# One product for both fp16 halves of the edge weights, and VectorE adds the halves, in the second edge pass of a graph network kernel

## The chip, the cores and the metric

The kernel runs on one core of one Trainium2 chip. The metric is the device time of one launch in microseconds (us). TensorE is PE here (its weight loads are PEld), VectorE is DVE, ScalarE is ACT, GpSimd is POOL, SyncE is SP.

## The reference, cut to what matters

Two layers of a graph transformer over 1250 nodes and 21250 edges, all in fp32. The change touches the edge part of the second layer, which is:

```python
kv_in = jnp.concatenate([h[src], edge_feat], axis=-1)
k = _mlp(kv_in, hk_W1, ...).reshape(-1, NH, HEAD)      # 16 heads of 32
v = _mlp(kv_in, hv_W1, ...).reshape(-1, NH, HEAD)
q = _mlp(h, hq_W1, ...).reshape(-1, NH, HEAD)
logits = jnp.sum(q[dst] * k, axis=-1) / sqrt(HEAD)
mx = segment_max(logits, dst)
ex = jnp.exp(logits - mx[dst])
den = segment_sum(ex, dst)
m = (ex / den[dst])[..., None] * v
out = segment_sum(m, dst)
```

`_mlp` is a product, a layer norm, a relu and a second product. The edges are sorted by `dst`.

## The kernel before, in words

The edges are cut into CH = 170 chunks of P = 125. `edge_pass` runs twice: mode "k" makes the logits, mode "v" (the second pass, `V` true) makes the values, weighs them with the exponentials, and sums them by node. The second pass computes per chunk c:

- `hidden`: the product of the edge features with W1, three fp16 products of 512 columns (lines 2029 to 2031) into the bank `peh`;
- `add` (line 1809, VectorE): the gathered node part is added, giving `ehs`;
- `deviation` (ACT), `invert` and `normalise` (lines 1825 and 1832, VectorE): the layer norm, giving `exh`;
- `flip_xh` (line 2039): four transposes; `relu` and `r_high` (ACT), `r_low` (line 1820, VectorE): relu, and its split in two fp16 parts;
- `product` (line 2049): twelve fp16 products of 512 columns into `pey`;
- `weigh` (line 1894, VectorE): times the weights of the edges, giving `ewv`; `wv_high` (line 1910) and `wv_low` (line 1915) split it into two fp16 parts `ewp`; `compare` (line 1905) makes the 0/1 matrix `eS` that says which edges of the chunk have the same destination;
- `total` on PE (lines 2074 and 2076): `eS` times both parts of `ewp` into the bank `peo`, 512 columns each, and `eS` times both parts of the weights `env.LP` (fp16, high and low) into the bank `ped`, 16 columns each, both summed there;
- `total` on ACT (lines 1986 and 1987): copies `peo` and the 16 columns of `ped` into a row of `etot`, which GpSimd scatters to memory (line 1793). GpSimd also gathers the node part of later chunks (line 1780).

All queues are written by hand: each engine has a function `step(j, u)` for c = 8j + u, in which its calls for several chunks stand in a fixed order, and runs them in that order. `chunks` runs the first 16 steps and the last ones unrolled and the others in a loop. The orders in the second pass are:

- PE, step c: hidden(c), flip_xh(c-2), product(c-4), total(c-6)
- VectorE, step c: add(c), ef_low(c+1), invert(c-1), weigh(c-5), compare(c-5), normalise(c-1), wv_high(c-5), r_low(c-3), wv_low(c-5)
- ACT, step c: total(c-7), copy_ef(c+1), deviation(c), relu(c-2), r_high(c-2)
- GpSimd, for each c: gather of chunk c (waits for add(c-4)), scatter of chunk c-11 (waits for ACT's total)

add(c) waits for hidden(c). PE's total(c) waits for wv_low(c), compare(c) and for ACT's total(c-1), since `peo` and `ped` are one bank each. `hs`, `xh`, `peh`, `pet`, `pey` and `ewp` have two buffers, `etot` four.

Of the kernel before, what the change touches and what calls it, by code (L numbers as in the profile page):

```python
# [16 lines left out]
ACT = mybir.ActivationFunctionType  # L17
AX = mybir.AxisListType
# [5 lines left out]
P = 125  # L24
N = 1250
T = N // P
D = 512
# [4 lines left out]
CH = E // P  # L32
# [3 lines left out]
NH = 16  # L36
HD = D // NH
QW = D + NH
# [30 lines left out]
class Env:  # L69
# [16 lines left out]
    def sb(self, ctx, name, shape, dt=F32):  # L86
        return ctx.enter_context(self.nc.sbuf_tensor(f"{name}_{self.stage}", shape, dt))
# [1576 lines left out]
UN = 8  # L1664
RB = 4
# [7 lines left out]
def at(j, u, d):  # L1673

    q, r = divmod(u + d, UN)
    return j + q, r
# [13 lines left out]
def edge_pass(env, mode, edge_attr, tab, dst, agg, peaks, ahead=None):  # L1690
# [3 lines left out]
    V = mode == "v"  # L1694
# [1 line left out]
    b = CH * ci  # L1696
    names = ("efT_hi", "efT_lo", "h_ps", "hs", "sq", "std", "rstd", "xh", "tr", "relu", "r_hi", "r_lo", "y", "prod",
             "red", "logit", "piece_in", "piece_lt", "piece_fwd", "piece_max", "piece_kept", "piece_back", "piece_sub",
             "piece_exp", "piece_hi", "piece_lo", "ends_stored", "wv", "wv_hi", "wv_lo", "sz", "tot_ps", "tot", "eps")
    f = {n: env.sem("edge_" + n) for n in names}  # L1700
    ring = lambda n: [env.sem(f"edge_{n}{i}") for i in range(UN)]
    ef_in, g_in, q_in, d_in, sc_out = ring("attr_loaded"), ring("hidden_gathered"), ring("q_gathered"), ring("dst_loaded"), ring("scattered")
# [6 lines left out]
    def at_group(j, u, when, back, act_on):  # L1709

        if V or u != when:
            return
        g = j - back
        if not isinstance(g, int):
            act_on(g, 128)
        elif 0 <= g < NG:
            act_on(g, NH * min(GC, CH - GC * g))
# [5 lines left out]
    with ExitStack() as ctx:  # L1723
# [7 lines left out]
        eps = sb("eeps", [P, 1])  # L1731
# [3 lines left out]
        if V:  # L1735
            wv = sb("ewv", [P, D])
            wp = sb("ewp", [P, 2, 2, D], F16)
            dr = sb("edr", [P, RB, P], I32)
            S = sb("eS", [P, 2, P], F16)
            tot = sb("etot", [P, RB, QW])  # L1740
# [8 lines left out]
        if V:  # L1749
            po, pd = env.banks(ctx, "peo", 1)[0], env.banks(ctx, "ped", 1)[0]  # L1750
        with nc.Block() as block:
            @block.sync
            def _(sp):
                for c in range(CH + LATE):
                    if V and c == 8:
                        for rows, gs in ((128, slice(0, NG - 1)), (NH * (CH % GC), slice(NG - 1, NG))):
                            sp.dma_start(peaks[0:rows, gs, :], env.ends[0:rows, gs, :]).then_inc(f["ends_stored"], 16)
                    if ahead and c % 16 == 8:
                        ahead.start(sp, c // 16, c // 16 + 1)
                    if c < CH:  # L1760
                        if c >= RB:
                            sp.wait_ge(f["efT_lo"], b + c - RB + 1)
                        sp.dma_start(ef[:, c % RB, :], edge_attr[c, :, :]).then_inc(ef_in[c % UN], 16)
                    x = c - LATE
                    if V and c == CH:
                        sp.wait_ge(f["ends_stored"], 32)
                    if V and x >= 0:
                        if x >= RB:
                            sp.wait_ge(f["sz"], x - RB + 1)
                        sp.dma_start(dr[:, x % RB, :], bcast(dst[sl(x)], P, P)).then_inc(d_in[x % UN], 16)  # L1770

            @block.gpsimd
            def _(g):

                for c in range(CH + LAG):
                    if c < CH:
                        u = c % UN
                        if c >= RB:
                            g.wait_ge(f["hs"], b + c - RB + 1)
                        g.indirect_dma_start(out=hg[:, u % RB, :], out_offset=None, in_=tab[mode][:, :],  # L1780
                                             in_offset=bass.IndirectOffsetOnAxis(ap=env.srci[:, c:c + 1], axis=0))\
                         .then_inc(g_in[u], 16)
                    x = c - LATE
                    if not V and 0 <= x < CH:
                        if x >= RB:
                            g.wait_ge(f["logit"], x - RB + 1)
                        g.indirect_dma_start(out=qg[:, x % RB, :], out_offset=None, in_=tab["q"][:, :],  # L1787
                                             in_offset=bass.IndirectOffsetOnAxis(ap=env.dsti[:, x:x + 1], axis=0))\
                         .then_inc(q_in[x % UN], 16)
                    if V and c >= LAG:  # L1790
                        x = c - LAG
                        g.wait_ge(f["tot"], x + 1)
                        g.indirect_dma_start(out=agg[:, :], out_offset=bass.IndirectOffsetOnAxis(ap=env.scati[:, x:x + 1], axis=0),  # L1793
                                             in_=tot[:, x % RB, :], in_offset=None, bounds_check=N + CH - 1, oob_is_err=False)\
                         .then_inc(sc_out[x % UN], 16)
                if V:
                    for u in range(UN):
                        g.wait_ge(sc_out[u], 16 * uses[u])

            @block.vector  # L1800
            def _(dve):
# [47 lines left out]
                def logits(j, u):  # L1849
                    c = UN * j + u  # L1850
                    dve.wait_ge(f["red"], c + 1)
                    dve.tensor_tensor(env.L[:, bass.ds(c * NH, NH)], red[:, :], qg[:, u % RB, D:QW], ALU.add).then_inc(f["logit"], 1)  # L1852
# [59 lines left out]
                def wv_low(j, u):  # L1912
                    c = UN * j + u
                    dve.wait_ge(f["wv_hi"], c + 1)
                    dve.tensor_tensor(wp[:, u % 2, 1, :], wv[:, :], wp[:, u % 2, 0, :], ALU.subtract).then_inc(f["wv_lo"], 1)  # L1915

                dve.memset(eps[:, :], EPS * UP2 * UP2).then_inc(f["eps"], 1)
                ef_low(0, 0)

                def step(j, u):  # L1920
                    c = UN * j + u
                    static = isinstance(c, int)
                    if V and static and c == 1:
                        weights_low()
                    if not V and (not static or 0 <= c - 6 < CH):
                        logits(*at(j, u, -6))
                    if not static or c < CH:
                        add(j, u)
                    if not static or c + 1 < CH:
                        ef_low(*at(j, u, 1))  # L1930
                    if not static or 0 <= c - 1 < CH:
                        invert(*at(j, u, -1))
                    if not static or 0 <= c - 5 < CH:
                        (weigh if V else times_q)(*at(j, u, -5))
                    if V and (not static or 0 <= c - 5 < CH):
                        compare(*at(j, u, -5))
                    if not static or 0 <= c - 1 < CH:
                        normalise(*at(j, u, -1))
                    if V and (not static or 0 <= c - 5 < CH):
                        wv_high(*at(j, u, -5))  # L1940
                    if not static or 0 <= c - 3 < CH:
                        r_low(*at(j, u, -3))
                    if not static or 0 <= c - 5 < CH:
                        (wv_low if V else sum_heads)(*at(j, u, -5))
                    at_group(j, u, 0, 2, piece_max)
                    at_group(j, u, 3, 2, piece_subtract)
                chunks(dve, step, LAST)
# [2 lines left out]
            def _(act):  # L1950
# [29 lines left out]
                def total(j, u):  # L1980
                    c = UN * j + u
                    act.wait_ge(f["tot_ps"], c + 1)
                    jb, ub = at(j, u, -RB)
                    if not (isinstance(jb, int) and jb < 0):
                        act.wait_ge(sc_out[ub], 16 * (jb + 1))
                    act.activation(tot[:, u % RB, 0:D], po[0:P, :], ACT.Copy)
                    act.activation(tot[:, u % RB, D:QW], pd[0:P, 0:NH], ACT.Copy).then_inc(f["tot"], 1)

                def piece_in(g, rows):
                    act.wait_ge(f["logit"], GC * g + rows // NH)  # L1990
# [32 lines left out]
            def _(pe):  # L2023
# [41 lines left out]
                def total(j, u):  # L2065
                    c = UN * j + u
                    pe.wait_ge(f["wv_lo"], c + 1)
                    pe.wait_ge(f["sz"], c + 1)
                    if not (isinstance(c, int) and c < 1):
                        pe.wait_ge(f["tot"], c)  # L2070
                    if isinstance(c, int) and c < 1:
                        pe.wait_ge(f["piece_lo"], len(WEIGHT_PARTS))
                    for part in range(2):
                        pe.matmul(po[0:P, :], S[:, u % 2, :], wp[:, u % 2, part, :], start=(part == 0), stop=(part == 1))
                    for part in range(2):
                        last = pe.matmul(pd[0:P, 0:NH], S[:, u % 2, :], env.LP[:, part, bass.ds(c * NH, NH)],
                                         start=(part == 0), stop=(part == 1))
                    last.then_inc(f["tot_ps"], 1)

                def step(j, u):  # L2080
                    c = UN * j + u
# [377 lines left out]
```

## Time and profile before

| | |
|---|---|
| runs | 2486.75, 2490.96, 2492.01 us; median 2490.96 |
| the profiled execution's own time | 2488.13 us |
| its span, first to last instruction | 2486.4 us |
| mean granted PE clock over the span | 0.957 of 2.4 GHz |
| busy, share of the span | PE 92%, DVE 77%, ACT 58%, POOL 45% |
| second edge pass | about 1320 to 2050 us |

Busy times are those of the profiler, in which the end of a matmul is modelled, and they are means over all stages. L12 is line 12 of the kernel. The rows further down are from the page and from questions put to the trace of this one execution. Times in them are us from the start of the span, durations of one instruction in ns where a row says so.

### The profile page before, as it was taken

The page shows a single profiled execution, that of the slowest core. Times are in us where ns is not written, and L with a number is a line of the kernel's source. Part 1 is how long each engine was busy: PE and PEld are TensorE (multiplying, and loading weights), DVE is VectorE, ACT ScalarE, POOL GpSimd, SP SyncE. Part 2 cuts the span into 40 slices and gives each one's busy share as a digit, 9 for nine tenths or more (in the row PEclk, how much of TensorE's full clock was granted, in tenths as well). Part 3 has the DMA queues.
Part 4 walks back from the last instruction along what each step waited for, and adds up shares of the span by engine and source line. Part 5 has one row for each costly group of instructions (what it writes and reads, how often), then busy time and mean ns, then how long its engine had stood idle before and what let it go on. Part 6 is the DMA issues. An engine that isn't in the chain of part 4 may idle for free. (4 is left out here: it accounts for less than half of the span.)

```text
span 2486.4 us, 39768 instructions
## 1 busy us (share of the span) xinstructions
PE 2291.2 (92%) x11098; PEld 1472.2 (59%) x11098; DVE 1911.9 (77%) x4486; ACT 1445.0 (58%) x3890; POOL 1124.1 (45%) x897
## 2 busy tenths in 40 slices
PE   5999898979799999999997999999999998998767
PEld 3574344645466666666664666666666665745534
DVE  6464564855589999999997999999999984538774
ACT  1120222412488888888887888888888972100621
POOL 6777340000266666666654666666666640021000
PEclk9998899989799999999998999999999998998988
DMA  8000122042365555555544555444444422022001
GB/s 257 2 2 1 24 64 88 14 81 75 89 160 161 159 158 160 158 158 158 158 132 115 112 112 114 100 96 95 97 94 96 97 52 64 1 29 55 0 1 42
DMA packets 281710, 225.96 MB, mean 91 GB/s; under 512 B 181349, under 2 KB 225123, under 8 KB 281625
## 3 DMA queue, kind: packets, MB, share of 16 engines
q0 software_dynamic: 157760, 135.99, 21.7%
q1 hardware_dynamic: 121802, 82.53, 14.5%
q10 hardware_dynamic: 2063, 6.40, 0.8%
q8 instruction: 41, 0.67, 0.1%
q14 instruction: 44, 0.36, 0.1%
HBM read 203.63 MB, written 62.11 MB: 107 GB/s over the span
## 5 line engine op out<-in xcount | busy, mean ns | idle before, releaser
L2049 PE MATMUL pey<-W2Ev,erT 128*125 128x512 f16 x2040 | 468.4, 379 | 0.0
L2049 PE MATMUL pey<-W2Ek,erT 128*125 128x512 f16 x2040 | 468.3, 379 | 0.0
L1780 POOL DMA_INDIRECT hg<-hidden_k,srci x170 | 212.9, 1252 | 361.3 <-POOLq L84 307.7
L2049 PEld LDWEIGHTS pey<-W2Ek,erT 128*125 128x125 f16 x2040 | 272.8, 136 | 136.4 <-issue 0.2
L2049 PEld LDWEIGHTS pey<-W2Ev,erT 128*125 128x125 f16 x2040 | 272.3, 136 | 136.1 <-DVE erT L1820 0.2
L1780 POOL DMA_INDIRECT hg<-hidden_v,srci x170 | 209.6, 1233 | 238.3 <-DVE ehs L1809 225.1
L1809 DVE TENSOR_TENSOR ehs<-peh,hg 125x512 f32<-125x512 f32 x340 | 235.2, 692 | 81.1 <-PE peh L2031 72.8
L1961 ACT ACTIVATE esq<-ehs 125x512 f32<-125x512 f32 x340 | 214.2, 630 | 138.2 <-DVE ehs L1809 138.0
L1787 POOL DMA_INDIRECT eqg<-queries,dsti x170 | 206.0, 1212 | 161.8 <-DVE logits L1852 160.6
L1793 POOL DMA_INDIRECT aggregate<-etot,scati x170 | 232.2, 1366 | 69.8 <-issue 52.0
L1972 ACT ACTIVATE er<-pet,edge_bek,edge_gk 128x125 f32<-128x125 f32 x680 | 250.8, 447 | 0.3 <-PE pet L2039 0.3
L1972 ACT ACTIVATE er<-pet,edge_bev,edge_gv 128x125 f32<-128x125 f32 x680 | 250.9, 448 | 0.1
L247 POOL DMA_INDIRECT counts<-cnum,cidx x170 | 205.3, 1208 | 65.0 <-issue 51.2
L1820 DVE TENSOR_TENSOR erT<-er,erT 128x500 f16<-128x500 f32 x340 | 227.5, 669 | 0.0
L1978 ACT ACTIVATE erT<-er 128x500 f16<-128x500 f32 x340 | 210.9, 620 | 10.8
L1832 DVE TENSOR_SCALAR exh<-ehs,ers 125x512 f32<-125x512 f32 x340 | 206.7, 608 | 0.6
L2039 PE MATMUL pet<-ident,exh 125*128 125x125 f32 x1360 | 203.1, 271 | 0.0
L2039 PEld LDWEIGHTS pet<-ident,exh 125*128 125x128 f32 x1360 | 170.3, 142 | 53.4 <-issue 1.8
L1894 DVE SCALAR_TENSOR_TENSOR ewv<-pey,logits 125x512 f32<-125x512 f32 x170 | 114.6, 674 | 3.3 <-PE pey L2049 3.0
L1840 DVE TENSOR_TENSOR eprod<-pey,eqg 125x512 f32<-125x512 f32 x170 | 114.2, 672 | 2.5 <-PE pey L2049 2.5
L1915 DVE TENSOR_TENSOR ewp<-ewv,ewp 125x512 f16<-125x512 f32 x170 | 115.4, 679 | 0.1
L1847 DVE TENSOR_REDUCE ered<-eprod 125x16 f32<-125x512 f32 x170 | 115.4, 679 | 0.1
(447 smaller groups left out, 4083.7 us busy)
## 6 DMA issues: line engine op xcount, KB each, us to landing
ef<-in_edge_attr SPq DMA_DIRECT2D x340, 64.0 KB, 4.4
edr<-in_dst SPq DMA_DIRECT2D x170, 61.0 KB
counts<-shared ACTq DMA_DIRECT2D x1, 3750.0 KB, 12.9
aggregate<-shared SPq DMA_DIRECT2D x1, 2937.0 KB, 20.2
shared<-counts SPq DMA_DIRECT2D x10, 273.4 KB
counts<-cnum,cidx POOLq DMA_INDIRECT x170, 2.6
hg<-hidden_k,srci POOLq DMA_INDIRECT x170, 5.6
eqg<-queries,dsti POOLq DMA_INDIRECT x170, 5.4
```

The source lines that it names most:

```text
L247: g.indirect_dma_start(out=self.cnt[:, :], out_offset=bass.IndirectOffsetOnAxis(ap=self.cidx[:, c:c + 1], axis=0), in_=self.cnum16[:, c:c ...
L1780: g.indirect_dma_start(out=hg[:, u % RB, :], out_offset=None, in_=tab[mode][:, :], in_offset=bass.IndirectOffsetOnAxis(ap=env.srci[:, c:c ...
L1787: g.indirect_dma_start(out=qg[:, x % RB, :], out_offset=None, in_=tab["q"][:, :], in_offset=bass.IndirectOffsetOnAxis(ap=env.dsti[:, x:x + ...
L1793: g.indirect_dma_start(out=agg[:, :], out_offset=bass.IndirectOffsetOnAxis(ap=env.scati[:, x:x + 1], axis=0), in_=tot[:, x % RB, :], in_of ...
L1809: dve.tensor_tensor(hs[:, u % 2, :], pe_h[u % 2][0:P, :], hg[:, u % RB, :], ALU.add).then_inc(f["hs"], 1)
L1820: dve.tensor_tensor(rT[:, u % RB, 1, :], r32[:, u % RB, :], rT[:, u % RB, 0, :], ALU.subtract).then_inc(f["r_lo"], 1)
L1832: dve.tensor_scalar(xh[:, u % 2, :], hs[:, u % 2, :], rs[:, u:u + 1], None, ALU.mult).then_inc(f["xh"], 1)
L1961: act.activation(sq[:, :], hs[:, u % 2, :], ACT.Square, accum_out=ssq[:, u:u + 1]).then_inc(f["sq"], 1)
L1972: last = act.activation(r32[:, u % RB, sl(k)], pt[u % 2][:, sl(k)], ACT.Relu, scale=G[:, k:k + 1], bias=BE[:, k:k + 1])
L1978: act.activation(rT[:, u % RB, 0, :], r32[:, u % RB, :], ACT.Copy).then_inc(f["r_hi"], 1)
L2039: last = pe.transpose(pt[u % 2][:, sl(k)], xh[:, u % 2, sl(k, 128)], env.ident[0:P, 0:P])
L2049: last = pe.matmul(py[u % 2][0:P, :], rT[:, u % RB, r, sl(k)], W2[:, w2, k, :], start=(k == 0 and r == w2), stop=(k == KC - 1 and r == 1))
```

## The change

PE's `total` multiplies `eS` with both fp16 parts of the weights in one product of 2 x 16 columns, which lie side by side in `ped` instead of being summed there. VectorE gets a new call `denominators`, the last of its step c and for chunk c-7, which adds the two halves of `ped` into columns 512 to 527 of `etot`. ACT's copy of these columns goes. A new semaphore `den` counts the new calls; PE's total(c) and the scatter of chunk x wait for it beside `tot`.

```diff
@@ gpsimd @@
                         g.wait_ge(f["tot"], x + 1)
+                        g.wait_ge(f["den"], x + 1)
@@ vector @@
+                def denominators(j, u):
+                    c = UN * j + u
+                    dve.wait_ge(f["tot_ps"], c + 1)
+                    jb, ub = at(j, u, -RB)
+                    if not (isinstance(jb, int) and jb < 0):
+                        dve.wait_ge(sc_out[ub], 16 * (jb + 1))
+                    dve.tensor_reduce(tot[:, u % RB, D:QW], pd[0:P, 0:2 * NH].rearrange("p (r h) -> p h r", r=2), AX.X, ALU.add)\
+                       .then_inc(f["den"], 1)
...
                     if not static or 0 <= c - 5 < CH:
                         (wv_low if V else sum_heads)(*at(j, u, -5))
+                    if V and (not static or 0 <= c - 7 < CH):
+                        denominators(*at(j, u, -7))
                     at_group(j, u, 0, 2, piece_max)
@@ scalar @@
-                    act.activation(tot[:, u % RB, 0:D], po[0:P, :], ACT.Copy)
-                    act.activation(tot[:, u % RB, D:QW], pd[0:P, 0:NH], ACT.Copy).then_inc(f["tot"], 1)
+                    act.activation(tot[:, u % RB, 0:D], po[0:P, :], ACT.Copy).then_inc(f["tot"], 1)
@@ tensor @@
                         pe.wait_ge(f["tot"], c)
+                        pe.wait_ge(f["den"], c)
...
-                    for part in range(2):
-                        last = pe.matmul(pd[0:P, 0:NH], S[:, u % 2, :], env.LP[:, part, bass.ds(c * NH, NH)],
-                                         start=(part == 0), stop=(part == 1))
-                    last.then_inc(f["tot_ps"], 1)
+                    pe.matmul(pd[0:P, 0:2 * NH].rearrange("p (r h) -> p r h", r=2), S[:, u % 2, :], env.LP[:, :, bass.ds(c * NH, NH)],
+                              start=True, stop=True).then_inc(f["tot_ps"], 1)
```

## Rows read from the trace of the kernel before

**Rows 1.** The page, part 1: busy us (share of the span) xinstructions.
```profile
PE 2291.2 (92%) x11098; PEld 1472.2 (59%) x11098; DVE 1911.9 (77%) x4486; ACT 1445.0 (58%) x3890; POOL 1124.1 (45%) x897
```

**Rows 2.** Windows: a stretch, then busy us of each engine, clock, DMA share, GB/s.
```profile
1500.00:1600.00 100.00, 100.00 (x546) 67.78 (x545) 93.32 (x215) 89.41 (x262) 61.78 (x48) 1.00 0.49 107
```

**Rows 3.** Tile peh, 1400 to 2000 us: duration ns min/median/max, first and last start; then waits.
```profile
L1809 DVE TENSOR_TENSOR ehs<-peh,hg x142: 690/692/693, 1402.9 to 1997.8; 125x512 f32<-125x512 f32 x142
...
  PE peh L2031: 40.2, 125
```

**Rows 4.** Timeline, 1600 to 1608.6 us: start us, duration us, instruction, [idle before <-releaser].
```profile
1599.71 0.60 PE L2074 MATMUL peo<-ewp,eS 125*125 125x512 f16 x2
...
1603.93 0.60 PE L2074 MATMUL peo<-ewp,eS 125*125 125x512 f16 x2
...
1604.70 0.38 PE L2030 MATMUL peh<-W1Ev,efT 128*125 128x512 f16 x1
1604.91 0.38 PE L2031 MATMUL peh<-W1Ev,efT 128*125 128x512 f16 x1
...
1601.11 0.69 DVE L1809 TENSOR_TENSOR ehs<-peh,hg 125x512 f32<-125x512 f32 x1 [0.27 <-PE peh L2031]
```

**Rows 5.** Timeline of VectorE in a later chunk.
```profile
1352.25 0.69 DVE L1809 TENSOR_TENSOR ehs<-peh,hg 125x512 f32<-125x512 f32 x1 [0.26 <-PE peh L2031]
...
1353.72 0.28 DVE L1905 TENSOR_SCALAR eS<-edr,dstf 125x125 f16<-125x125 int32 x1
1353.91 0.78 DVE L1832 TENSOR_SCALAR exh<-ehs,ers 125x512 f32<-125x512 f32 x1
...
1355.53 0.68 DVE L1915 TENSOR_TENSOR ewp<-ewv,ewp 125x512 f16<-125x512 f32 x1
```

**Rows 6.** Tiles ehs (1319 to 1344.1 us) and peo (whole span): first and last start.
```profile
L1809 DVE TENSOR_TENSOR ehs<-peh,hg x8: 678/688/692, 1320.4 to 1344.0; 125x512 f32<-125x512 f32 x8
...
L2074 PE MATMUL peo<-ewp,eS x340: 377/380/401, 1342.4 to 2046.7; 125*125 125x512 f16 x170
```

**Rows 7.** Timeline of PE and VectorE early in the second pass.
```profile
1346.63 0.60 PE L2074 MATMUL peo<-ewp,eS 125*125 125x512 f16 x2
...
1344.02 0.68 DVE L1809 TENSOR_TENSOR ehs<-peh,hg 125x512 f32<-125x512 f32 x1
...
1347.43 0.68 DVE L1915 TENSOR_TENSOR ewp<-ewv,ewp 125x512 f16<-125x512 f32 x1
1348.03 0.69 DVE L1809 TENSOR_TENSOR ehs<-peh,hg 125x512 f32<-125x512 f32 x1
```

**Rows 8.** Timeline, 2044 to 2050 us, the end of the second pass.
```profile
2044.57 0.18 ACT L1987 ACTIVATE etot<-ped 125x16 f32<-125x16 f32 x1
...
2044.89 0.62 PE L2074 MATMUL peo<-ewp,eS 125*125 125x512 f16 x2 [0.85 <-ACT etot L1987]
```

**Rows 9.** Tile logits, 700 to 1300 us; and a group of 1400 to 2000 us, busy, mean ns.
```profile
L1852 DVE TENSOR_TENSOR logits<-ered,eqg x163: 170/175/178, 700.8 to 1298.3; 125x16 f32 x152, 125x16 f32<-125x16 f32 x11
...
L1832 DVE TENSOR_SCALAR exh<-ehs,ers 125x512 f32<-125x512 f32 x143 | 107.1, 749 | 0.0
```

**Rows 10.** Timeline of GpSimd and VectorE, 1600 to 1608.6 us.
```profile
1602.10 1.22 POOL L1780 DMA_INDIRECT hg<-hidden_v,srci  x1 [1.34 <-DVE ehs L1809]
1603.62 1.35 POOL L1793 DMA_INDIRECT aggregate<-etot,scati  x1 [0.30 <-issue]
1606.83 1.33 POOL L1780 DMA_INDIRECT hg<-hidden_v,srci  x1 [1.86 <-DVE ehs L1809]
...
1605.33 0.69 DVE L1809 TENSOR_TENSOR ehs<-peh,hg 125x512 f32<-125x512 f32 x1 [0.26 <-PE peh L2031]
...
1607.01 0.47 DVE L1832 TENSOR_SCALAR exh<-ehs,ers 125x512 f32<-125x512 f32 x1
```

**Rows 11.** Windows of two stretches before the second pass, columns as in rows 2.
```profile
42.00:60.00 18.00, 14.92 (x55) 7.69 (x54) 7.88 (x22) 4.57 (x12) 14.35 (x13) 1.00 1.03 318
...
1315.00:1325.00 10.00, 3.08 (x6) 1.03 (x6) 4.92 (x9) 6.11 (x12) 4.20 (x4) 0.50 0.45 124
```

More of the change, by code:

```diff
@@ L1698, in edge_pass @@
              "red", "logit", "piece_in", "piece_lt", "piece_fwd", "piece_max", "piece_kept", "piece_back", "piece_sub",
-             "piece_exp", "piece_hi", "piece_lo", "ends_stored", "wv", "wv_hi", "wv_lo", "sz", "tot_ps", "tot", "eps")
+             "piece_exp", "piece_hi", "piece_lo", "ends_stored", "wv", "wv_hi", "wv_lo", "sz", "tot_ps", "tot", "den", "eps")
     f = {n: env.sem("edge_" + n) for n in names}
```

## The prediction

> **What bounds the kernel now.** I read the page first: TensorE is busy for 92% of the span and VectorE for 77% [rows 1]. Such shares are means over stages, so I asked for the stretch that the change touches. In the second edge pass PE is busy for all of 100 us, VectorE for 93, ScalarE for 89, at the full clock [rows 2]. The addition of line 1809, once per chunk, starts 142 times between 1402.9 and 1997.8 us [rows 3]: one chunk takes (1997.8 - 1402.9) / 141 = 4.22 us. VectorE's one wait in the loop is for the hidden product of line 2031, 40.2 us over 142 chunks [rows 3], or 0.28 us a chunk. PE's own timeline says the same: its products follow each other without idle time, and from one peo product to the next (1599.71 to 1603.93) 4.22 us pass [rows 4]. So PE's issue sets the pace, and VectorE has 0.28 us to spare. A saving on PE is worth its full amount only until VectorE or a loop through both engines ends later.
>
> **Who runs ahead of whom.** I call "step c" what each engine does in its call step(c). Of the additions there are eight up to 1344.0 us and the first peo product starts at 1342.4 [rows 6]: 1344.02 is therefore add(7) and opens VectorE's step 7, and the peo product at 1342.4 belongs to PE's step 6, the next one, total(1), to step 7. That one starts at 1346.63, while wv_low(2), with which VectorE ends its step 7, starts only at 1347.43 [rows 7]. In the steady loop it is no different. VectorE's step lasts from the add at 1352.25 to 1355.53 + 0.68, which is 3.96 us [rows 5]; the next peo product starts 2.82 us after an add (1601.11 to 1603.93) [rows 4]. PE's total(c-6) thus starts about 1.1 us before VectorE ends step c.
>
> **The change, part by part.**
>
> *One ped product instead of two.* From the first peo start to the start of line 2030 it takes 0.77 us (1603.93 to 1604.70), in which three products of 512 columns and both ped products are issued; one of 512 columns takes 0.21 (1604.70 to 1604.91), 0.215 over the stretch [rows 4]. That leaves 0.77 - 3 x 0.215 = 0.12 for the pair, 0.06 each. The new one streams 16 columns more, at 0.215/512 a column under 0.01. The saving is 0.05 us a chunk, with bounds 0.03 and 0.06; over 170 chunks 8.5 us, if PE stays the bound.
>
> The Trainium skill (TensorE: Matmul & The Clock Gate, section Back-to-back issue gap) puts a product of up to 64 columns at some 60 cycles, 25 ns. By that page alone, an estimate, the saving would be 4 us instead of 8.5; the trace's 0.06 each stands against it.
>
> *ScalarE's copy of the denominators goes.* It frees part of an engine that has idle time in each chunk (89 of 100 us busy [rows 2]) and that PE doesn't wait for: worth nothing.
>
> *VectorE's reduction comes in.* No row shows one from 125x32 to 125x16. Nearest is line 1852, 125x16, at 0.175 us [rows 9]; an upper bound is line 1905 with 125 columns, 0.28 [rows 5]. With 32 elements read I take 0.19, near the first; bounds 0.17 and 0.28. Between starts such small ones cost less, line 1905's 0.28 only 0.19 (1353.72 to 1353.91) [rows 5]; I take 0.12. By itself that would fit into the 0.28 us that VectorE has to spare.
>
> *The new wait closes a ring.* This is the term that decides. denominators(c-7) is the last call of VectorE's step c. PE's total(c-6), in PE's step c, now waits for it, since both use the one bank ped. Behind total(c-6) in PE's queue, which runs in order, stands hidden(c+1); VectorE's step c+1 opens with add(c+1), which waits for hidden(c+1). So PE can no longer run total(c-6) and hidden(c+1) beside VectorE's step c; they come after it, and VectorE stands idle meanwhile. One turn of the ring:
> - add(c) to the start of wv_low(c-5), 1352.25 to 1355.53: 3.28 us [rows 5].
> - wv_low's start to the next instruction's start, 1347.43 to 1348.03: 0.60 [rows 7].
> - the reduction: 0.19.
> - its semaphore to the peo product. At the end of the pass PE does wait for ScalarE's last copy, which ends at 2044.57 + 0.18 = 2044.75, and peo starts at 2044.89 [rows 8]: 0.14. No row shows PE waiting on VectorE here, so the bounds are wide: 0.05, a third of it, and 0.20, half as much again.
> - from peo's start to the next add, 1599.71 to 1601.11: 1.40 [rows 4], less the 0.05 saved: 1.35.
>
> The sum is 5.56 us. Line 1832's instructions are not all alike, the mean of 143 being 0.749 [rows 9]. Most collide with GpSimd's gather, which starts 1.0 us after the add (1601.11 [rows 4] to 1602.10 [rows 10]); where the gather starts 1.5 after the add (1605.33 to 1606.83), line 1832 takes 0.47 [rows 10]. In the new ring the gather still starts 1.0 after the add, as it waits for nothing else, so the collision stays, and the few short ones take 0.03 off at most: 5.55 us. The growth is 5.55 - 4.22 = 1.33 us a chunk.
>
> How many times: totals wait for a reduction from step 7 on, additions follow up to 169. So add(8) to add(169) are each pushed once, 162 times, and the work behind add(169) once more: 163 x 1.33 = 217 us. After chunk 169 no add holds VectorE, so its shortened step (under 3.96 - 0.6) overlaps PE's again; the last two totals wait for wv_low(169) and a reduction in turn, about 1 us more. The sum is 218.
>
> *The scatter's added wait.* GpSimd's scatter(c-7) now starts after VectorE's step c, about 4.07 + 0.3 after the add, and takes 1.35 [rows 10]: over at 5.7, while the next gather is due at 5.55 + 1.0. Behind it in GpSimd's queue stands only that gather: free. A slot of etot is used again four chunks, 22 us, later: free. ScalarE's and SP's queues get no new wait.
>
> Total: 2488.1 (the profiled execution's own time, 1.7 more than its span) + 218 = 2706 us. That execution lies 2.8 us under the median of the runs; I predict 2708. "No change" means within 0.2%, 5 us, about what a measurement of this kernel can tell.
>
> **The rivals.**
> 1. *The ring closes, as above*: 2708, range 2690 to 2735. For it: the order of the starts [rows 7]. Chance 0.80.
> 2. *The reduction comes in time* (the other side): if VectorE finished step c before PE reached total(c-6), no wait would arise. PE would need 4.22 - 0.05 = 4.17, VectorE 4.01 (1344.02 to 1348.03, a full step and little waiting [rows 7]) + 0.12 = 4.13, and the gain be 8.5 us: 2482. It decides if VectorE's reduction ends less than 2.8 us after the add; by the ring's terms it is 4.07. Chance 0.04, and 0.01 for a time within 0.2%.
> 3. *The collision on line 1832 goes away* with the scatter at another place: (0.749 - 0.47) x 163 = 45 us less: 2663. Against it: the gather's start is tied to the add. Chance 0.06.
> 4. *The clock falls.* PE will be idle for about 1.2 us in each 5.55. If the clock halves, PE's work of 4.17 becomes 8.3 and exceeds the ring: +2.75 us for each such chunk; for a third of the 163 chunks 150 us: 2858. Against it: from 42 to 60 us PE was busy for 14.9 of 18 us, 83%, and the granted clock was 1.00; at 0.50 it stood where PE was busy for 3.1 of 10 us [rows 11]. The new loop would be busy for about 4.3 of 5.55 us, 78%, near the first. Chance 0.09.
>
> The Trainium skill (same page, section A second HAM failure mode: psum-queue depth-cycling) says that frequent short idling between groups of matmuls, made by a wait on PSUM banks, can let the clock swing; that is rival 4's mechanism. By that rule the time would be rival 4's; the row from 42 to 60 us [rows 11] does not bear it out.
>
> **How the numbers follow.** The predicted time is rival 1's. Low end: rival 3 with the reduction at 0.17 and the semaphore at 0.05, 163 x 0.11 = 18 lower, would be 2645; with about half of that 18 it is 2653. High end: reduction 0.28 and semaphore 0.20 add 0.15 x 163 = 24, so 2732; clock dips in 6 chunks add 17: 2749. Left outside are rivals 2 and most of 4, 0.13. Faster 0.04, same 0.01, slower 0.95.
>
> **What will show it.** PE peo (line 2074) with idle time before it in nearly each chunk, about 1.2 us, ended by VectorE's reduction; add to add 5.55 us; VectorE's idle time before line 1809 some 1.5 us, ended by the hidden product; ScalarE idle before its etot copy; one ped product and 0.05 us less between peo and the next hidden product; the pass about 218 us longer, all other stages as before; clock 1.00. The prediction is wrong if peo starts before VectorE's step ends.

## The result, and the profile after

The change makes the kernel slower. Its median is 2725.15 us (2722.38 to 2726.29, 4 runs) against 2488.86 us (2486.18 to 2492.01, 4 runs) for the kernel before, run beside it: ratio 1.0948, 95% interval 1.0931 to 1.0965. The forecast was 2708 us, range 2653 to 2749. The direction, the mechanism and the range held. One term of the sum was left out, the loop's edge; taking the loop away gained 13.3 us, most of the 17 us missing.

The page of the kernel after shows it in the stage concerned: the digits of PE (busy tenths in 40 slices of the span) fall from 9 to 7 there, and are about what they were elsewhere. First the kernel before, then after:

```profile
PE   5999898979799999999997999999999998998767
```

```profile
PE 2316.2 (85%) x10928; PEld 1452.1 (53%) x10928; DVE 1930.4 (71%) x4656; ACT 1450.8 (53%) x3720; POOL 1102.1 (40%) x897
...
PE   5989899886999999999677777777777777998876
...
PEclk9998999998999999999899999999999998988988
```

The granted clock is 1.00 from 1340 to 2270 us, nearly all of the pass, and lower only between stages (0.79 from 1300 to 1340 us, 0.72 from 2270 to 2300).

No engine is near its limit now: 77, 71, 67 and 43 of 100 us are busy, where PE had all of 100 [rows 2]. The window below has the same columns.

```profile
1500.00:1600.00 100.00, 76.63 (x389) 48.05 (x389) 71.14 (x177) 67.03 (x176) 43.19 (x36) 1.00 0.39 86
```

When all engines idle a good part of each chunk, the pace is set by a chain that goes around. The waits of the stretch from 1400 to 2200 us (us in total, times, longest) name its members. Before, over as many additions, VectorE's wait for the hidden product was 40.2 us in all [rows 3].

```profile
DVE ehs L1810 <- PE peh L2042: 229.0, 142, 2.0
...
PE peo L2086 <- DVE etot L1924: 182.8, 142, 1.5
ACT etot L1998 <- PE ped L2087: 152.4, 142, 1.2
```

PE waits for VectorE's reduction in each of the 142 chunks, and VectorE for PE's hidden product in each. One turn in the timeline, VectorE first, then PE (line numbers are higher than before, by one on VectorE and by 11 or 12 on PE: 1810 is the add, 1833 normalise, 1916 wv_low, 1924 the reduction; on PE 2086 is peo, 2087 ped, 2040 to 2042 the hidden product):

```profile
1700.46 0.69 DVE L1810 TENSOR_TENSOR ehs<-peh,hg 125x512 f32<-125x512 f32 x1 [1.50 <-PE peh L2042]
...
1702.11 0.83 DVE L1833 TENSOR_SCALAR exh<-ehs,ers 125x512 f32<-125x512 f32 x1
...
1703.78 0.68 DVE L1916 TENSOR_TENSOR ewp<-ewv,ewp 125x512 f16<-125x512 f32 x1
1704.39 0.18 DVE L1924 TENSOR_REDUCE etot<-ped 125x16 f32<-125x32 f32 x1
1706.07 0.69 DVE L1810 TENSOR_TENSOR ehs<-peh,hg 125x512 f32<-125x512 f32 x1 [1.51 <-PE peh L2042]
```

```profile
1704.71 0.62 PE L2086 MATMUL peo<-ewp,eS 125*125 125x512 f16 x2 [1.27 <-DVE etot L1924]
1705.17 0.18 PE L2087 MATMUL ped<-weights_of_edges,eS 125*125 x1
1705.19 0.41 PE L2040 MATMUL peh<-W1Ev,efT 128*125 128x512 f16 x1
1705.44 0.38 PE L2041 MATMUL peh<-W1Ev,efT 128*125 128x512 f16 x1
1705.66 0.38 PE L2042 MATMUL peh<-W1Ev,efT 128*125 128x512 f16 x1
```

Read it around: add 1700.46, wv_low 1703.78 (3.32), reduction 1704.39 (0.61), its end 1704.57 (0.18), peo 1704.71 (0.14), add 1706.07 (1.36). That is 5.61 us, each hop behind the other. Before, the last hop lay beside VectorE's step. The new wait costs PE 1.27 us of idle time, where it had none, and takes VectorE's from 0.27 [rows 4] to 1.50.

The mean of the loop is higher than this turn. The addition starts 142 times between these two:

```profile
L1810 DVE TENSOR_TENSOR ehs<-peh,hg x142: 690/692/693, 1401.1 to 2198.8; 125x512 f32<-125x512 f32 x142
```

(2198.8 - 1401.1) / 141 = 5.66 us, against 4.22 [rows 3]: 1.44 more, and 163 x 1.44 = 234 of the 236 us by which the medians differ. Where 5.66 comes from when a turn takes 5.61 is seen in a row of adds (a part of VectorE's timeline):

```profile
1564.68 0.69 DVE L1810 TENSOR_TENSOR ehs<-peh,hg 125x512 f32<-125x512 f32 x1 [1.50 <-PE peh L2042]
...
1570.29 0.69 DVE L1810 TENSOR_TENSOR ehs<-peh,hg 125x512 f32<-125x512 f32 x1 [1.51 <-PE peh L2042]
...
1576.43 0.69 DVE L1810 TENSOR_TENSOR ehs<-peh,hg 125x512 f32<-125x512 f32 x1 [2.04 <-PE peh L2042]
...
1582.14 0.69 DVE L1810 TENSOR_TENSOR ehs<-peh,hg 125x512 f32<-125x512 f32 x1 [1.67 <-PE peh L2042]
...
1587.90 0.69 DVE L1810 TENSOR_TENSOR ehs<-peh,hg 125x512 f32<-125x512 f32 x1 [1.71 <-PE peh L2042]
...
1593.46 0.69 DVE L1810 TENSOR_TENSOR ehs<-peh,hg 125x512 f32<-125x512 f32 x1 [1.51 <-PE peh L2042]
```

The steps are 5.61, 6.14, 5.71, 5.76 and 5.56 us long. Once in eight steps, which is the length of the loop's body, there is a late one, with two somewhat late ones and a slightly short one behind it: 0.54 + 0.11 + 0.16 - 0.04 = 0.77 us over 5.60, for each of 19 bodies 15 us. The weight loads and products of PE in the late step say where:

```profile
1574.77 0.14 PEld L2087 LDWEIGHTS ped<-weights_of_edges,eS 125*125 125x125 f16 x1
1575.27 0.13 PEld L2040 LDWEIGHTS peh<-W1Ev,efT 128*125 128x125 f16 x1 [0.37 <-issue]
```

```profile
1575.76 0.38 PE L2042 MATMUL peh<-W1Ev,efT 128*125 128x512 f16 x1
```

The weight load of the hidden product is waiting for nothing that the profile shows ("issue"), for 0.37 us, between the last instruction of one body (ped) and the first of the next. And VectorE's add at 1576.43 starts 0.29 us after the hidden product's end (1575.76 + 0.38), where 0.03 is usual (1705.66 + 0.38 to 1706.07). The next two adds start 0.19 and 0.23 after it. Both queues are late at the edge of the loop. For PE the stretch from 1400 to 2200 us has 17 such waits of this weight load, one for each body of eight.

VectorE's part of this is already in the trace of the kernel before:

```profile
1613.77 0.69 DVE L1809 TENSOR_TENSOR ehs<-peh,hg 125x512 f32<-125x512 f32 x1 [0.27 <-PE peh L2031]
...
1618.24 0.69 DVE L1809 TENSOR_TENSOR ehs<-peh,hg 125x512 f32<-125x512 f32 x1 [0.52 <-PE peh L2031]
...
1622.36 0.69 DVE L1809 TENSOR_TENSOR ehs<-peh,hg 125x512 f32<-125x512 f32 x1 [0.17 <-PE peh L2031]
...
1626.62 0.69 DVE L1809 TENSOR_TENSOR ehs<-peh,hg 125x512 f32<-125x512 f32 x1 [0.31 <-PE peh L2031]
...
1630.64 0.69 DVE L1809 TENSOR_TENSOR ehs<-peh,hg 125x512 f32<-125x512 f32 x1
```

```profile
1617.57 0.38 PE L2031 MATMUL peh<-W1Ev,efT 128*125 128x512 f16 x1
```

The add at 1618.24 also starts 0.29 us after the hidden product's end, and the next two 0.19 and 0.23. These steps are 4.47, 4.12, 4.26 and 4.02 us long, again once in eight. But their sum is 16.87, as of four steps of 4.22: PE doesn't wait for VectorE there, and what the late adds lose is made up for before it matters. In the ring nothing makes up for it.

### The profile page after: what moved, and what is told of

The parts are those of the page before. It is cut to its first block and busy times, and to the rows that moved or that the text cites. A ratio compares the mean times of both kernels' runs of the same rounds, so it can differ in the third digit from the quotient of the medians.

```text
span 2722.4 us, 39781 instructions
## 1 busy us (share of the span) xinstructions
PE 2316.2 (85%) x10928; PEld 1452.1 (53%) x10928; DVE 1930.4 (71%) x4656; ACT 1450.8 (53%) x3720; POOL 1102.1 (40%) x897
## 3 DMA queue, kind: packets, MB, share of 16 engines
q1 hardware_dynamic: 121802, 82.53, 13.3%
## 5 line engine op out<-in xcount | busy, mean ns | idle before, releaser
L1794 POOL DMA_INDIRECT aggregate<-etot,scati x170 | 208.5, 1227 | 464.8 <-DVE etot L1924 428.6
L2086 PE MATMUL peo<-ewp,eS 125*125 125x512 f16 x340 | 104.7, 390 | 210.7 <-DVE etot L1924 209.8
L1998 ACT ACTIVATE etot<-peo 125x512 f32<-125x512 f32 x170 | 101.5, 597 | 183.4 <-PE ped L2087 183.4
L2086 PEld LDWEIGHTS peo<-ewp,eS 125*125 125x125 f16 x340 | 32.7, 135 | 281.7 <-DVE ewp L1916 244.2
```

## The experiments

All of them are of the second pass alone; ratios are to the kernel before, run on the same chip.

**The reduction ahead of or behind the add.** One call moved; work, waits and semaphores stay.

```diff
                     if not static or c < CH:
                         add(j, u)
+                    if V and (not static or 0 <= c - 7 < CH):
+                        denominators(*at(j, u, -7))
...
                         (wv_low if V else sum_heads)(*at(j, u, -5))
-                    if V and (not static or 0 <= c - 7 < CH):
-                        denominators(*at(j, u, -7))
```

> The changed kernel with one line moved: VectorE calls denominators(c-7) right behind add(c) instead of last in its step. All work, waits and semaphores stay. Ring theory: the reduction then ends under 1 us after the add, PE reaches total(c-6) 2.8 us after it, nothing waits, and PE's saved 0.05 us a chunk shows: 2481 us (2476 to 2490), PE without idle time before peo, 4.17 us a chunk. Rival A (VectorE's added work and waits themselves cost the time, wherever they stand): 2725. Rival B (PE is no longer the bound, VectorE's 4.01 + 0.12 plus waits is): 2488, no change.

Measured: 2481.42 us, ratio 0.9972 (0.9961 to 0.9982). The same two lines ahead of `add`:

> The same with denominators(c-7) ahead of add(c), where VectorE stood idle for 0.27 us a chunk waiting for the hidden product. Ring theory: ped of chunk c-7 is complete 0.7 us before the add can start, so the reduction lies inside the wait: 2480 us, at or a little under the version with it behind the add. Rival: its wait for tot_ps comes late and pushes the add: 2490 or more.

Measured: 2480.03 us, ratio 0.9968 (0.9956 to 0.9980). This is the fastest full version of the study, ahead of both kernels. In its window PE is busy for all of the time again and VectorE for 97 of 100:

```profile
1500.00:1600.00 100.00, 100.00 (x532) 67.47 (x531) 96.53 (x242) 89.10 (x242) 62.62 (x48) 1.00 0.50 110
```

```profile
L1810 DVE TENSOR_TENSOR ehs<-peh,hg x145: 678/692/693, 1400.3 to 1999.3; 125x512 f32<-125x512 f32 x145
```

(1999.3 - 1400.3) / 144 = 4.16 us a chunk. So the added reduction, the added waits of PE, VectorE and GpSimd and the shared bank cost nothing here. The loss of 236 us is the place of one call in VectorE's queue. Between the two places the intervals don't decide.

**The reduction one call earlier.** It asks whether the loss is a length, as the forecast's sum has it, or a fixed price.

```diff
+                    if V and (not static or 0 <= c - 7 < CH):
+                        denominators(*at(j, u, -7))
                     if not static or 0 <= c - 5 < CH:
                         (wv_low if V else sum_heads)(*at(j, u, -5))
-                    if V and (not static or 0 <= c - 7 < CH):
-                        denominators(*at(j, u, -7))
```

> denominators(c-7) one call earlier than in the changed kernel, ahead of wv_low(c-5). Ring theory: the turn loses exactly wv_low's 0.60 us between starts, since PE then waits for the reduction alone: 163 x 0.60 = 98 us less than the changed kernel, 2627 us, 5.05 us a chunk on the mean. Rival (the loss is a fixed price of a wait or of the PSUM bank's use by two engines, not a length on VectorE's queue): 2725 as before.

Measured: 2626.67 us, ratio 1.0552 (1.0536 to 1.0568), 98.5 us under the changed kernel. PE still waits for the reduction in each chunk, but less (81.2 us over 119 chunks of the stretch from 1400 to 2000 us):

```profile
PE peo L2086 <- DVE etot L1924: 81.2, 119, 0.9
```

The additions start 119 times between 1402.8 and 1999.4 us, 5.06 us a chunk, which is 0.60 under 5.66. The turn is a sum, and wv_low was a term of 0.60 in it.

**The hidden product ahead of the wait.** The other way to open the ring: the reduction stays last, PE still waits for it, but the product that VectorE needs next is no longer behind that wait.

```diff
 # PE's step
-                    if not static or c < CH:
+                    if not V and (not static or c < CH) or V and static and c == 0:
                         hidden(j, u)
...
+                    if V and (not static or c + 1 < CH):
+                        hidden(*at(j, u, 1))
                     if V and (not static or 0 <= c - 6 < CH):
                         total(*at(j, u, -6))
 # ScalarE's step
-                    if V and (not static or 0 <= c - 7 < CH):
-                        total(*at(j, u, -7))
                     if not static or c + 1 < CH:
                         copy_ef(*at(j, u, 1))
+                    if V and (not static or 0 <= c - 7 < CH):
+                        total(*at(j, u, -7))
```

> The changed kernel with denominators(c-7) still last in VectorE's step and PE's total(c-6) still waiting for it, but hidden(c+1) is issued ahead of total(c-6) on PE, so that add(c+1) is no longer behind the wait; ScalarE's copy_ef(c+1) goes ahead of its total(c-7) for the same reason. Ring theory: PE still waits at times, but VectorE no longer waits for PE behind it; the pace is PE's 4.17 or VectorE's 4.13 us with the 0.14 of the semaphore, 4.17 to 4.3 us a chunk: 2480 to 2502, I say 2488. Rival (a wait of PE for the end of VectorE's step costs the same wherever hidden stands): 2725.

Measured: 2499.25 us, ratio 1.0033 (1.0022 to 1.0044). 226 of the 236 us are gone although PE's `total` has the same wait for the same late reduction; PE is busy for 99.5 of 100 us. GpSimd's scatter waits for that reduction here too (153.1 us over 122 chunks of the stretch from 1400 to 2000 us), so its added wait isn't what cost the time. Two calls were moved, PE's and ScalarE's; ScalarE's alone was not run. What is left, 4.27 us a chunk instead of 4.16, is above the 2488 I named and inside the span given. The timelines have a short wait of PE, VectorE's reduction ending at 1600.31 and peo starting 0.14 later, 0.43 after the last hidden product instead of 0.215:

```profile
1600.13 0.18 DVE L1924 TENSOR_REDUCE etot<-ped 125x16 f32<-125x32 f32 x1
```

```profile
1600.02 0.38 PE L2042 MATMUL peh<-W1Ev,efT 128*125 128x512 f16 x1
1600.45 0.62 PE L2086 MATMUL peo<-ewp,eS 125*125 125x512 f16 x2
```

Which of PE's, VectorE's and ScalarE's short waits makes up the rest of the 0.11 was not separated.

**The second pass without a loop.** All steps of VectorE, ScalarE and PE written out, once with the change and once without:

```diff
-def chunks(eng, step, last):
+def chunks(eng, step, last, unrolled=False):
+    if unrolled:
+        for c in range(last + 1):
+            step(*divmod(c, UN))
+        return
...
-                chunks(dve, step, LAST)
+                chunks(dve, step, LAST, V)
```

The call on ScalarE and that on PE are changed in the same way.

> The changed kernel with the second pass written out, 177 steps without a loop on VectorE, ScalarE and PE; order and waits stay. In the changed kernel the turn is 5.60 us in most steps, but 6.1 in the last step of each loop body of eight and 5.7 to 5.75 in the two after it, 0.8 us for each of 19 bodies. Theory (the loop's branch and register work, hidden before by queues that ran ahead, are exposed by the ring): 15 us less than the changed kernel, 2710. Rival (these steps are late for another reason, such as the DMA rings): 2725. Second rival (written-out code is itself slower to fetch): over 2725.

Measured: 2711.81 us, ratio 1.0896 (1.0881 to 1.0910), 13.3 us under the changed kernel; by the lowest and highest runs of either the gain is between 6 and 18 us. The late steps are gone: all are 5.59 to 5.63 us long but for some of 5.27 to 5.29, in which normalise (line 1837 here) is a short one of 0.47. Two adds of one timeline, and the whole stretch from 1400 to 2000 us:

```profile
1620.36 0.69 DVE L1814 TENSOR_TENSOR ehs<-peh,hg 125x512 f32<-125x512 f32 x1 [1.50 <-PE peh L2046]
...
1625.97 0.69 DVE L1814 TENSOR_TENSOR ehs<-peh,hg 125x512 f32<-125x512 f32 x1 [1.51 <-PE peh L2046]
```

```profile
L1814 DVE TENSOR_TENSOR ehs<-peh,hg x108: 690/691/693, 1403.0 to 1999.0; 125x512 f32<-125x512 f32 x108
```

(1999.0 - 1403.0) / 107 = 5.57 us a chunk. The kernel before without its loop:

> The kernel before with the second pass written out, the control to the written-out changed kernel. Theory (the loop's edges cost time only where the queues can't run ahead): PE's queue is full in the kernel before, so nothing changes, 2489 us within 0.2%. Rival (written-out code is worth 13 us to any version of this pass): 2476.

Measured: 2493.24 us, ratio 1.0008 (0.9999 to 1.0017). No gain without the ring, though the late adds go there too: the steps from 1400 to 1700 us are 4.21 or 4.22 us, without a 4.47. So the loop's edges cost nothing while PE always has work in its queue, and about 13 us once each engine waits for the other at the edge. What at the edge delays the queues was not separated, nor VectorE's share in the gain from PE's.

**The one product alone.** ScalarE copies the first 16 of the 32 columns; the low halves of the weights are missing from the denominators.

```diff
-                    for part in range(2):
-                        last = pe.matmul(pd[0:P, 0:NH], S[:, u % 2, :], env.LP[:, part, bass.ds(c * NH, NH)],
-                                         start=(part == 0), stop=(part == 1))
-                    last.then_inc(f["tot_ps"], 1)
+                    pe.matmul(pd[0:P, 0:2 * NH].rearrange("p (r h) -> p r h", r=2), S[:, u % 2, :], env.LP[:, :, bass.ds(c * NH, NH)],
+                              start=True, stop=True).then_inc(f["tot_ps"], 1)
```

> The kernel before with the one product of 32 columns alone: ScalarE copies the first 16 columns of ped as before, VectorE gets nothing. The low halves of the weights are left out of the denominators. Theory (PE is the bound and a small product costs it 0.06 us, the wider one 0.01 more): 0.05 x 170 = 8.5 us less, 2480. The other price, 25 ns a product: 2484. Rival (PE's issue is not the bound): 2489.

Measured: 2481.32 us, ratio 0.9963 (0.9951 to 0.9975), 9.1 us less than before. The addition starts 144 times between 1402.0 and 1996.9 us:

```profile
L1809 DVE TENSOR_TENSOR ehs<-peh,hg x144: 690/692/693, 1402.0 to 1996.9; 125x512 f32<-125x512 f32 x144
```

4.16 us a chunk, 0.06 under before. All that the change can gain is here, and the version with the reduction ahead of the add keeps it.

## Why the prediction was right, and where it fell short

- *What bounds the kernel*: held. Less work on PE alone shortened the pass by what it freed (the one product alone).
- *The saving of 0.05 us a chunk, 8.5 us*: 0.06 and 9.1. The Trainium skill's 25 ns (TensorE: Matmul & The Clock Gate, Back-to-back issue gap), which that section gives for a product by itself, would have given 4 us, an estimate; the interval, 6 to 12 us, leaves it out.
- *ScalarE's copy is worth nothing*: with it (the one product alone, ratio 0.9963) and without it (the reduction ahead of the add, 0.9968) the times agree.
- *The hops of the turn*: add to wv_low 3.28 forecast and 3.32 measured; wv_low to reduction 0.60 and 0.61; the reduction 0.19 and 0.18; its semaphore to peo 0.14 and 0.14; peo to add 1.35 and 1.36.
- *The ring*: shown from three sides, by moving the call out (2480), by shortening the turn by a known term (2627 forecast, 2626.67 measured), and by taking the add out from behind the wait (2499).
- *The step that fell short* is the mean turn, "the few short ones take 0.03 off at most: 5.55 us". Measured is 5.66 with the loop, and 5.57 without it. The sum took each hop at its usual value and had no term for the loop's edge. It cost 0.10 a chunk, about 15 us in all by the row of adds, and 13.3 when taken away. Most of it could have been read beforehand: the adds of the kernel before that start 0.29, 0.19 and 0.23 us after the product's end, instead of 0.04 or 0.03, are 0.6 us a body or 12 us in all. What that trace does not show is PE's 0.37. As growth, 218 us were forecast and 236 measured; the edge's 13 and the 3 of the next point make up most of these 18.
- *The scatter's added wait, costed at nothing*, was a little wrong too. I had the scatter start 0.3 us after the reduction; it starts 1.00 after (1704.57 to 1705.57), so it ends only 0.3 before the gather starts, and 0.30 us is what GpSimd also sat idle, by "issue", before a scatter that nothing held up [rows 10]:

```profile
1705.57 1.23 POOL L1794 DMA_INDIRECT aggregate<-etot,scati  x1 [2.85 <-DVE etot L1924]
1707.10 1.22 POOL L1780 DMA_INDIRECT hg<-hidden_v,srci  x1 [0.30 <-DVE ehs L1810]
```

The gather follows the add by 1.02 to 1.05 us in 82 of 141 chunks from 1400 to 2200 us, where before it was 0.98 or 0.99 in 130 of 142, and line 1833, which collides with it, takes 0.83 in the turn shown and not 0.78 [rows 5]. In the mean of the loop it is 0.768 against 0.749 [rows 9], as in 43 chunks the gather still starts after 0.98 or 0.99 and 16 short ones remain: 0.02 a chunk, 3 us.

- *The rivals*: the reduction did not come in time. The collision did not go away; it grew. The clock did not fall: it was 1.00 from 1340 to 2270 us, with PE idle for 1.27 us at a time and busy for 77%. The Trainium skill's rule on short idling between groups of matmuls (same page, A second HAM failure mode: psum-queue depth-cycling) would have let it swing; this trace does not agree.

## What to carry to other kernels

Before adding a wait between two queues written by hand, write down for the waiting instruction what stands behind it, who waits for that, and where in its own queue the releasing instruction stands: if it stands behind a consumer of what the waiting engine will do next, the two engines take turns, whatever the slack of either. Put a small consumer of a shared bank at the head of its engine's step, where its input has long been ready, and not at the end, where it is convenient. When a ring is to be costed, add the loop's edge to it: delays that queues running ahead had made up for come out. Look for them in the trace before the change, in starts that are late once in each body of the loop.

## What was not expected of the hardware

- At the end of a loop body the first weight load of the next body was issued 0.37 us late on PE, and VectorE's add started 0.29 us after its release, the next two 0.19 and 0.23; in all 0.77 us for a body. VectorE's late adds stand in the kernel before too, but they cost time only where the engines wait for each other: written out, the changed kernel gained 13.3 us, the kernel before nothing.
- Where a gather of GpSimd starts 0.98 to 1.05 us after the add, normalise on VectorE ends 1.44 to 1.46 us after the gather's start, in all 125 such chunks of the changed kernel and all 130 of the kernel before, and takes 0.75 to 0.84 us. Where the gather starts 1.12 us after the add or later, it takes 0.47 or 0.48. So 0.04 us more for the gather are 0.04 more for normalise. That the one holds up the other is read from these times; no experiment moved the gather alone.
